# A shared expert's second product in three fp32r matmuls, with GpSimd making the remainders

## Chip, core and metric

The kernel runs on one core of one Trainium2 chip. A core has five engines that run side by side and meet only at semaphores: TensorE (PE in the profile; PEld is its weight load), VectorE (DVE), ScalarE (ACT), GpSimd (POOL) and SyncE (SP), which issues DMAs. Each takes its instructions strictly in the order in which the program gives them. The metric is device time in microseconds (us); lower is better.

## What is computed

Two layers run over 4096 tokens of width 256: softmax attention and a mixture of experts, then linear attention and another mixture of experts. The change lies in the first mixture, in its shared expert:

```python
def relu2(x):
    return jnp.square(jax.nn.relu(x))
...
logits = jnp.einsum('th,eh->te', x.astype(jnp.float32), gate_w)
scores = jax.nn.sigmoid(logits)
...
shared = relu2(x @ shared_up_w.T) @ shared_down_w.T
return (shared + routed).reshape(orig_shape)
```

Every token also gets a choice of 8 of 32 experts from `scores` (two best groups of four, then the eight best experts), and the square roots of their weights are handed to the next stage.

## The kernel before

The program is a sequence of stages, each closed by a barrier over all engines. The change lies in one of them, `front_phase`, which in the profiled execution lasts from about 596 to 801 us of the span. It handles 8 chunks of 512 tokens in a pipeline of ten steps (`STEPS = CHUNKS + 2`). Step i has three chunks in hand: `at_a = i` (attention output transposed and projected), `at_n = i - 1` (normalised rows transposed, gate logits), `at_f = i - 2` (latent projection, shared expert). Nothing reorders the instructions: the `for i in range(STEPS)` loop of each engine is the order.

On PE a full step is: transposes of the attention output (`attended`), the latent product, `inner` 0 and 1, transposes of the normalised rows (`normalised`), `inner` 2 and 3, `projection`, `gates`, `second`, and small transposes of the scores. In steps 5, 7 and 9 two `root_columns` stand among them, which wait for the square roots that DVE finishes. `inner(g, s)` makes a 128x512 block of x @ shared_up for s = 0 to 3. ACT takes each through a Relu into `r` (L1066) and a Square into `su` (L1070). `second(g)` then multiplies the four blocks by `down`, for four tiles of 128 tokens, in float32; the program holds this as 16 matmuls a chunk and the trace shows two passes of each, so 32. DVE adds each tile to X (L1205).

The other products of the stage are already made as "three fp32r products": both operands are split into a high part in the type fp32r and a remainder, and high x high, remainder x high and high x remainder are summed in PSUM. ACT makes the high parts by a copy and DVE the remainders by a subtraction (L1166, L1175 for activations).

DVE also chooses the experts, for two chunks at a time. Its order in a step is: `attended_low` (L1166), `latent_low` (L1171), then in the odd steps from 3 on `group_sums` (12 small additions, maxima and minima, L1212 to L1220, each of which waits for the one before and reads two tensors in SBUF), in steps 5, 7 and 9 also `refined_roots` (L1261 to L1264), then `low` (L1175, which `gates` on PE needs), four `add_projection` (L1181; `projection` on PE may start its third tile only after the first of them), the statistics, and the four `add_second` with the rest of the choice between them. Tensors that lie in PSUM are HP, TR, YO and RT; the rest are in SBUF.

GpSimd has almost nothing to do in this stage: a memset, and the remainders of two weights (L908, L910).

Lines that set the order around the change:

```python
def second(g):
    pe.wait_ge(act_su, (g + 1) * SB)
...
def squares(g, s):
    n = g * SB + s
    act.wait_ge(pe_h, n + 1)
```

Of the kernel before, what the change touches and what calls it, by code (L numbers as in the profile page):

```python
# [16 lines left out]
F32 = mybir.dt.float32  # L17
F32R = mybir.dt.float32r
# [3 lines left out]
ALU = mybir.AluOpType  # L22
ACT = mybir.ActivationFunctionType
AX = mybir.AxisListType

P = 128
D = 256
KD = D // P
# [3 lines left out]
CHUNK = 512  # L32
CHUNKS = T // CHUNK
TPC = CHUNK // P
# [84 lines left out]
def attention_inputs_phase(nc, a, x, X, raw, q_parts, k_parts, v_rows, QR, KR, V, ident, identb, mask_q):  # L119

    R, G8 = 2 * KD, CHUNKS
    with Phase(nc, "inp") as ph:
        WH = ph.sb("WH", [P, KD, 3, D], F32R)
        WL = ph.sb("WL", [P, KD, 3, D], F32R)
        stats = ph.sb("stats", [P, TILES, 6])
# [88 lines left out]
        def _(act):  # L214
# [16 lines left out]
            def make_high(g):  # L231

                if g >= 2:
                    act.wait_ge(projected, (g - 1) * R)
                    act.wait_ge(v_proj, (g - 1) * TPC)
                act.wait_ge(transposed, g + 1)
                nc.scalar.activation(XH[:, g % 2], TR[:], ACT.Copy).then_inc(high_ready, 1)
# [24 lines left out]
            act.wait_ge(w_in, 48)  # L262
            nc.scalar.activation(WH[:], raw[:], ACT.Copy).then_inc(wh_ready, 1)
            make_high(0)
# [21 lines left out]
        def _(dve):  # L286
# [19 lines left out]
            def make_low(g):  # L306

                dve.wait_ge(high_ready, g + 1)
                nc.vector.tensor_tensor(XL[:, g % 2], TR[:], XH[:, g % 2].bitcast(F32), ALU.subtract)\
                    .then_inc(low_ready, 1)  # L310
# [14 lines left out]
            dve.wait_ge(wh_ready, 1)  # L325
            nc.vector.tensor_tensor(WL[:], raw[:], WH[:].bitcast(F32), ALU.subtract).then_inc(wl_ready, 1)
            make_low(0)
# [12 lines left out]
        def _(pe):  # L340
# [10 lines left out]
            def project(g, r):  # L351
# [5 lines left out]
                s = 0  # L357
                for W, xs in ((WH, XH), (WH, XL), (WL, XH)):
                    for k in range(KD):
# [5 lines left out]
            def project_values(g, j):  # L365
# [3 lines left out]
                s = 0  # L369
                for xs, W in ((XH, WH), (XL, WH), (XH, WL)):  # L370
                    for k in range(KD):
# [421 lines left out]
SB = SHARED // P  # L793
NW = LAT + SHARED


def front_phase(nc, a, AO, X, LH, LL, first_w, roots, ident, out, odd, rows):
# [5 lines left out]
    BG = BT * G  # L803
    with Phase(nc, "front") as ph:
        wo = ph.sb("wo", [P, KD, D])
        WOH = ph.sb("WOH", [P, KD, D], F32R)
        WOL = ph.sb("WOL", [P, KD, D], F32R)
        wu = ph.sb("wu", [P, KD, NW])
        WH = ph.sb("WH", [P, KD, NW], F32R)
        WL = ph.sb("WL", [P, KD, NW], F32R)  # L810
        wg = ph.sb("wg", [P, KD, E])
        GH = ph.sb("GH", [P, KD, E], F32R)
        GL = ph.sb("GL", [P, KD, E], F32R)
        down = ph.sb("down", [P, SB, D])
        bias_b = ph.sb("bias", [P, 1, E])
        zero = ph.sb("zero", [SPARE, ROW])
        AH_ = ph.sb("AH", [P, KD, CHUNK], F32R)
# [7 lines left out]
        XH = ph.sb("XH", [P, 2, KD, CHUNK], F32R)  # L825
        XL = ph.sb("XL", [P, 2, KD, CHUNK], F32R)
        r = ph.sb("r", [P, 2, CHUNK])
        su = ph.sb("su", [P, SB, CHUNK])
        scoresT = ph.sb("scoresT", [E, CHUNK])
        scores = ph.sb("scores", [P, 2, BT, E])  # L830
        sb_ = ph.sb("biased", [P, BT, E])
# [23 lines left out]
        YO = ph.ps("YO", [P, 2, CHUNK])  # L855
# [8 lines left out]
            "lines_ready pe_n act_xh dve_xl pe_l act_lh dve_ll pe_h act_r act_su pe_s dve_s")  # L864
        (pe_g, act_sig, pe_sc, act_sc, chain, positive, rooted, roots_ready, pe_ro, act_ro, stored0, stored1) = ph.sems(
            "pe_g act_sig pe_sc act_sc chain positive rooted roots_ready pe_ro act_ro stored0 stored1")
        stored = (stored0, stored1)
        block = ph.block()

# [4 lines left out]
        def tile(g, t):  # L874
            return g * TPC + t
# [28 lines left out]
        @block.gpsimd  # L904
        def _(pool):
            nc.gpsimd.memset(zero[:], 0.0).then_inc(zeroed, 1)
            pool.wait_ge(gh_ready, 1)
            nc.gpsimd.tensor_tensor(GL[:], wg[:], GH[:].bitcast(F32), ALU.subtract).then_inc(gl_ready, 1)  # L908
            pool.wait_ge(wh_ready, 1)
            nc.gpsimd.tensor_tensor(WL[:], wu[:], WH[:].bitcast(F32), ALU.subtract).then_inc(wl_ready, 1)  # L910

        @block.tensor
        def _(pe):
# [24 lines left out]
            def projection(g):  # L938
                pe.wait_ge(dve_al, g + 1)
                pe.wait_ge(wol_ready, 1)  # L940
                for t in range(TPC):
# [6 lines left out]
                    n = 0  # L948
                    for x, W in ((AH_, WOH), (AL_, WOH), (AH_, WOL)):
                        for k in range(KD):  # L950
# [21 lines left out]
            def latent(g):  # L972
                pe.wait_ge(wl_ready, 1)
                pe.wait_ge(act_sig, g + 1)
                product(2, (WH, WL), 0, P, g).then_inc(pe_l, 1)

# [5 lines left out]

            def second(g):
                pe.wait_ge(act_su, (g + 1) * SB)
                pe.wait_ge(down_in, 16)
                for t in range(TPC):
                    if t >= 2:
                        pe.wait_ge(dve_s, tile(g, t - 2) + 1)
                    elif g + 2 < CHUNKS:
                        pe.wait_ge(dve_p, tile(g + 2, t + 2) + 1)  # L990
                    else:
                        pe.wait_ge(dve_s, tile(g - 1, t + 2) + 1)
                    for s in range(SB):
                        ins = nc.tensor.matmul(YO[:, t % 2, 0:D], su[:, s, t * P:(t + 1) * P], down[:, s, :],
                                               start=(s == 0), stop=(s == SB - 1))
                    ins.then_inc(pe_s, 1)

            def roots_made(i):
# [52 lines left out]
        def _(act):  # L1051
# [11 lines left out]
            def squares(g, s):  # L1063
                n = g * SB + s
                act.wait_ge(pe_h, n + 1)
                nc.scalar.activation(r[:, s % 2], HP[:, s % 2], ACT.Relu).then_inc(act_r, 1)  # L1066
                if g >= 1:
                    act.wait_ge(pe_s, tile(g, 0))
                act.wait_ge(act_r, n + 1)
                nc.scalar.activation(su[:, s], r[:, s % 2], ACT.Square).then_inc(act_su, 1)  # L1070

            def high(g):
                act.wait_ge(pe_n, g + 1)
# [40 lines left out]
            act.wait_ge(wo_in, 16)  # L1114
            nc.scalar.activation(WOH[:], wo[:], ACT.Copy).then_inc(woh_ready, 1)
            for i in range(STEPS):
# [11 lines left out]
                if at_f is not None:  # L1128
                    latent_high(at_f)
                    squares(at_f, 0)  # L1130
# [23 lines left out]
        def _(dve):  # L1154
# [112 lines left out]
            dve.wait_ge(woh_ready, 1)  # L1267
            tt(WOL[:], wo[:], WOH[:].bitcast(F32), ALU.subtract).then_inc(wol_ready, 1)
            for i in range(CHUNKS + 1):
# [328 lines left out]
def linear_attention_phase(nc, X, XH, XL, ident, raw, wo_raw, dec_in, w_qkv, w_gate, w_out, rms_w, decays, kdec, bdec,  # L1598
# [9 lines left out]
    with Phase(nc, "lin") as ph:  # L1608
        WH = ph.sb("WH", [P, 4, KD, 2 * DH], F32R)
        WL = ph.sb("WL", [P, 4, KD, 2 * DH], F32R)  # L1610
        WO = ph.sb("WO", [P, 2, D])
        WOH = ph.sb("WOH", [P, 2, D], F32R)
        WOL = ph.sb("WOL", [P, 2, D], F32R)
        rms = ph.sb("rms", [P, H])
# [331 lines left out]
        def _(pe):  # L1946
# [42 lines left out]
            def output(i, g, j):  # L1989
# [3 lines left out]
                for half in range(2):  # L1993
                    pe.wait_ge(dve_acc[half], done(i - 1))
                    for b in range(2):
                        for n, (x, w) in enumerate(((goh, WOH), (goh, WOL), (gol, WOH))):
                            ins = nc.tensor.matmul(OUT[:, half, b, :], x[:, 2 * half + b, :], w[:, j],  # L1997
# [104 lines left out]
        def _(dve):  # L2102
# [8 lines left out]
            def weights_out(load, heads):  # L2111
                dve.wait_ge(wo_in, (load + 1) * 16)
                for j in range(2):
# [3 lines left out]
                    dve.wait_ge(wo_scaled, n)  # L2117
                    nc.vector.tensor_scalar(WOH[:, j], WO[:, j], 1.0, None, ALU.mult).then_inc(woh_ready, 1)
                    dve.wait_ge(woh_ready, n)
                    nc.vector.tensor_tensor(WOL[:, j], WO[:, j], WOH[:, j].bitcast(F32), ALU.subtract)\  # L2120
                        .then_inc(wo_ready, 1)
# [915 lines left out]
```

## Time and profile before

| what | value |
|---|---|
| time, median of 3 runs | 2849.91 us (2849.21 to 2852.32) |
| the profiled execution's own time | 2849.45 us |
| its span, first to last instruction | 2847.1 us |
| mean granted TensorE clock | 0.950 of full speed |
| PE busy | 2624.2 us, 92% of the span |
| DVE / ACT / POOL busy | 1706.1 / 1410.0 / 786.6 us |
| in the stage, 596 to 800 us: PE / DVE / ACT / POOL busy | 177.94 / 118.03 / 113.18 / 3.59 us |

The profiled execution lies 0.46 us below the median. Busy time is an average over stages with different limits; what the change is worth is read inside its stage. The granted clock is the share of TensorE's full 2.4 GHz that the chip lets through: 1.00 is 2.4 GHz, 0.50 is 1.2 GHz.

### The profile page before, as it was taken

Reading aid. Unit: us, or ns where it says so; the run is one execution under the profiler, and the core shown is the slowest. Engines: PE = TensorE matmul, PEld = TensorE weight load, DVE = VectorE, ACT = ScalarE, POOL = GpSimd, SP = SyncE. Lnnn points to the kernel's source line nnn. Section 1 sums busy time; section 2 is a strip of 40 time slices with the busy share of each in tenths; the row PEclk is TensorE's granted clock in tenths of the full one; section 3 lists DMA queues with packets and bytes.
Section 4 is the critical chain, followed back from the end, with each engine's and each line's share of the span. In section 5 each row is a group of like instructions: output and inputs, shape, how many; then the busy total and the mean of one; then the engine's idle time right before and its main releaser. Section 6 shows DMA issues by size and latency. Waiting matters only on the chain. (4 is left out here: it accounts for less than half of the span.)

```text
span 2847.1 us, 49896 instructions
## 1 busy us (share of the span) xinstructions
PE 2624.2 (92%) x17120; PEld 2103.3 (74%) x17120; DVE 1706.1 (60%) x3301; ACT 1410.0 (50%) x2606; POOL 786.6 (28%) x802
## 2 busy tenths in 40 slices
PE   7899999979979999899999999999999999986573
PEld 6444444448758888689998998989899899974452
DVE  7688888726678888665545545454544545567321
ACT  6477777766648878644333333333333333336310
POOL 3521212210052222122222222222222222224574
PEclk9799999989989999899999999999999999997665
DMA  8964645030055545422222222222222222223476
GB/s 253 214 109 63 84 70 81 14 102 3 4 194 179 192 184 189 139 49 50 74 50 59 53 60 49 49 61 51 58 50 66 46 50 61 47 74 124 115 169 125
DMA packets 409864, 260.98 MB, mean 92 GB/s; under 512 B 255904, under 2 KB 372032, under 8 KB 400896
## 3 DMA queue, kind: packets, MB, share of 16 engines
q1 hardware_dynamic: 401392, 243.59, 33.9%
q0 software_dynamic: 8256, 14.52, 3.0%
q8 instruction: 134, 2.20, 0.3%
q14 instruction: 82, 0.67, 0.1%
HBM read 182.09 MB, written 80.14 MB: 92 GB/s over the span
## 5 line engine op out<-in xcount | busy, mean ns | idle before, releaser
L1799 POOL TENSOR_TENSOR lin_o2sum<-lin_o2sum,lin_o 128x512 f32<-128x512 f32 x128 | 184.4, 1440 | 959.3 <-ACT lin_o L1863 959.3
L738 DVE TENSOR_REDUCE score_pm<-score_SM 128x1 f32<-128x512 f32 (+3 forms) x608 | 364.3, 655 | 80.6 <-PE score_SM L598 47.6
L692 ACT ACTIVATE score_PR<-score_SE 128x512 f32<-128x512 f32 (+1 forms) x640 | 309.7, 558 | 106.1 <-PE score_SE L626 102.4
L2136 DVE TENSOR_TENSOR C_acc<-lin_OUT,C_acc 128x512 f32<-128x512 f32 x240 | 165.2, 691 | 231.4 <-PE lin_OUT L1997 229.6
L1953 PE MATMUL lin_PJ<-C_XH,lin_WH 128*128 128x512 f32 x768 | 252.9, 410 | 2.1 <-DVE C_XL L2164 2.1
L1840 ACT ACTIVATE lin_qT<-lin_PJ 128x512 f32<-128x512 f32 x128 | 76.5, 598 | 353.5 <-PE lin_PJ L1953 353.5
L1953 PE MATMUL lin_PJ<-C_XL,lin_WH 128*128 128x512 f32 x768 | 240.7, 395 | 0.0
L598 PE MATMUL score_SM<-A_KR,A_QR 96*128 96x512 bf16 (+3 forms) x768 | 229.7, 340 | 11.7 <-DVEq L81 9.2
L1953 PE MATMUL lin_PJ<-C_XH,lin_WL 128*128 128x512 f32 x768 | 237.4, 390 | 0.0
L1868 ACT ACTIVATE lin_goh<-lin_go 128x512 fp32r<-128x512 f32 x128 | 81.0, 633 | 267.9 <-DVE lin_go L2272 267.9
L626 PE MATMUL score_SE<-A_QR,A_KR 99*128 99x512 bf16 (+3 forms) x768 | 210.4, 330 | 2.0 <-ACT score_PR L692 1.5
L2174 DVE STREAM_TRANSPOSE lin_kblk<-lin_kT 128x512 f32<-128x512 f32 x112 | 79.7, 711 | 214.8 <-ACT lin_kT L1844 214.5
L2063 PE MATMUL lin_O<-lin_sd,lin_v 128*128 128x128 f32 x1024 | 190.8, 276 | 9.8 <-POOL lin_qd L1794 4.2
L1499 ACT ACTIVATE experts_h<-experts_z 128x512 f32<-128x512 f32 x256 | 161.1, 629 | 70.7 <-DVE experts_z L1404 67.2
L1794 POOL TENSOR_TENSOR lin_qd<-lin_qT,lin_dec 128x512 f32<-128x512 f32 x128 | 165.0, 1289 | 72.0 <-DVE lin_dec L2236 72.0
L1404 DVE SCALAR_TENSOR_TENSOR experts_z<-experts_HP,experts_sq 128x512 f32<-128x512 f32 x256 | 173.9, 685 | 17.4 <-PE experts_HP L1536 14.3
L2063 PEld LDWEIGHTS lin_O<-lin_sd,lin_v 128*128 128x128 f32 x1024 | 158.2, 191 | 20.8 <-issue 13.7
L2066 PE MATMUL lin_O<-lin_qd,lin_kv 128*128 128x128 f32 x896 | 173.2, 275 | 0.0
L565 POOL TENSOR_SCALAR_AFFINE_SELECT score_PR<-score_PR 128x512 f32<-128x512 f32 x128 | 79.7, 635 | 333.5 <-ACT score_PR L692 333.5
L1953 PEld LDWEIGHTS lin_PJ<-C_XH,lin_WL 128*128 128x128 f32 x768 | 144.5, 188 | 34.1
L1953 PEld LDWEIGHTS lin_PJ<-C_XL,lin_WH 128*128 128x128 f32 x768 | 144.5, 188 | 34.0
L1411 DVE TENSOR_TENSOR experts_hl<-experts_h,experts_hh 128x512 fp32r<-128x512 f32 x192 | 139.1, 724 | 33.6 <-ACT experts_hh L1500 24.3
(372 smaller groups left out, 6488.7 us busy)
## 6 DMA issues: line engine op xcount, KB each, us to landing
experts_sq<-B_roots SPq DMA_DIRECT2D x64, 1024.0 KB, 4.7
k_turned<-lin_kblk SPq DMA_DIRECT2D x112, 256.0 KB, 2.0
lin_krow<-k_turned SPq DMA_DIRECT2D x448, 64.0 KB, 2.4
A_QR<-q_parts SPq DMA_DIRECT2D x96, 128.0 KB
A_KR<-k_parts SPq DMA_DIRECT2D x96, 128.0 KB
kept_GU<-L_ffn_gate_up_proj SPq DMA_DIRECT2D x48, 192.0 KB
v_rows<-inp_vt SPq DMA_DIRECT2D x32, 256.0 KB, 4.2
A_V<-v_rows SPq DMA_DIRECT2D x16, 512.0 KB
```

What stands on the lines that cost most here:

```text
L598: ins = nc.tensor.matmul(SM[:, count % RING, at:at + nk], QR[0:ROWS_QK, u, h0 + j, t * P:(t + 1) * P], KR[0:ROWS_QK, u, h0 + j, k0:k0 + nk ...
L626: ins = nc.tensor.matmul(SE[:, e % RING, at:at + nq], KR[0:ROWS_ALL, u, h, kt * P:(kt + 1) * P], QR[0:ROWS_ALL, u, h, q:q + nq], start=Tru ...
L692: nc.scalar.activation(PR[:, st % BUFS, h, 0:width], SE[:, e % RING, 0:width], ACT.Exp, scale=SCALE)\
L738: nc.vector.tensor_reduce(pm[:, n % 2, h0:h0 + nh, t, k0 // CHUNK], SM[:, count % RING, 0:nh * nk].rearrange("p (h k) -> p h k", h=nh), AX ...
L1404: nc.vector.scalar_tensor_tensor(z[:, e % 2], HP[:, e % BUFS], 0.0, sq[:, (e // QE) % BUFS, e % QE], ALU.max, ALU.mult).then_inc(dve_z, 1)
L1499: nc.scalar.activation(h[:, e % BUFS], z[:, e % 2], ACT.Square).then_inc(act_h, 1)
L1794: nc.gpsimd.tensor_tensor(qd[:], qT[:, j], dec[:, j, 0:1, :].to_broadcast([P, B4, BLK]), ALU.mult).then_inc(pool_qd, 1)
L1799: nc.gpsimd.tensor_tensor(o2sum[:, c], o2sum[:, c], o2[:], ALU.add).then_inc(pool_sum, 1)
L1953: ins = nc.tensor.matmul(PJ[:, bank], a[:, w, k, j * DH:(j + 1) * DH], x[:, k, :, c, :], start=(n == 0), stop=(n == 3 * KD - 1))
L2063: ins = nc.tensor.matmul(O[:, b, :], v[:, c % 2, b, j * DH:(j + 1) * DH], sd[:, b, :], start=True, stop=(c == 0))
L2066: ins = nc.tensor.matmul(O[:, b, :], kv[:, j, b, :], qd[:, b, :], start=False, stop=True)
L2136: nc.vector.tensor_tensor(dst, OUT[:, half], dst, ALU.add).then_inc(dve_acc[half], 1)
```

## The change

The second product becomes three fp32r products. ACT's Square now writes an fp32r tile, `suh`, as the high part. GpSimd squares `r` once more in float32 (`sq`) and subtracts the high part from it (`sul`), four such pairs a chunk, in the order in which ACT delivers the blocks. GpSimd also splits `down` at the start, into DH and DL. `second` on PE now waits for the last remainder of the chunk. The buffer `r` has two halves, and ACT's Relu now waits until GpSimd has squared the half that it is about to overwrite. Three remainders of weights (WOL, WL, DL) are written over the raw weights that they are made from.

```diff
         wo = ph.sb("wo", [P, KD, D])
+        WOL = nc.alloc_sbuf_tensor_at("front_WOL", [P, KD, D], F32R, offset=nc.sbuf_base - KD * D * 4)
         WOH = ph.sb("WOH", [P, KD, D], F32R)
-        WOL = ph.sb("WOL", [P, KD, D], F32R)
...
         down = ph.sb("down", [P, SB, D])
+        DL = nc.alloc_sbuf_tensor_at("front_DL", [P, SB, D], F32R, offset=nc.sbuf_base - SB * D * 4)
...
-        su = ph.sb("su", [P, SB, CHUNK])
+        sq = ph.sb("sq", [P, 2, CHUNK])
+        suh = ph.sb("suh", [P, SB, CHUNK], F32R)
+        sul = ph.sb("sul", [P, SB, CHUNK], F32R)
+        DH = ph.sb("DH", [P, SB, D], F32R)
...
             nc.gpsimd.tensor_tensor(WL[:], wu[:], WH[:].bitcast(F32), ALU.subtract).then_inc(wl_ready, 1)
+            pool.wait_ge(down_in, 16)
+            nc.gpsimd.tensor_scalar(DH[:], down[:], 1.0, None, ALU.mult).then_inc(dh_ready, 1)
+            pool.wait_ge(dh_ready, 1)
+            nc.gpsimd.tensor_tensor(DL[:], down[:], DH[:].bitcast(F32), ALU.subtract).then_inc(dl_ready, 1)
+            for g in range(CHUNKS):
+                for s in range(SB):
+                    n = g * SB + s
+                    pool.wait_ge(act_r, n + 1)
+                    if n >= 2:
+                        pool.wait_ge(pool_sul, n - 1)
+                    nc.gpsimd.tensor_tensor(sq[:, s % 2], r[:, s % 2], r[:, s % 2], ALU.mult).then_inc(pool_sq, 1)
+                    pool.wait_ge(pool_sq, n + 1)
+                    pool.wait_ge(act_su, n + 1)
+                    if g >= 1:
+                        pool.wait_ge(pe_s, g * TPC)
+                    nc.gpsimd.tensor_tensor(sul[:, s], sq[:, s % 2], suh[:, s].bitcast(F32), ALU.subtract)\
+                        .then_inc(pool_sul, 1)
...
             def second(g):
                 pe.wait_ge(act_su, (g + 1) * SB)
-                pe.wait_ge(down_in, 16)
+                pe.wait_ge(pool_sul, (g + 1) * SB)
+                pe.wait_ge(dl_ready, 1)
...
-                    for s in range(SB):
-                        ins = nc.tensor.matmul(YO[:, t % 2, 0:D], su[:, s, t * P:(t + 1) * P], down[:, s, :],
-                                               start=(s == 0), stop=(s == SB - 1))
+                    n = 0
+                    for x, W in ((suh, DH), (sul, DH), (suh, DL)):
+                        for s in range(SB):
+                            ins = nc.tensor.matmul(YO[:, t % 2, 0:D], x[:, s, t * P:(t + 1) * P], W[:, s, :],
+                                                   start=(n == 0), stop=(n == 3 * SB - 1))
+                            n += 1
...
                 act.wait_ge(pe_h, n + 1)
+                if n >= 2:
+                    act.wait_ge(pool_sq, n - 1)
                 nc.scalar.activation(r[:, s % 2], HP[:, s % 2], ACT.Relu).then_inc(act_r, 1)
...
-                nc.scalar.activation(su[:, s], r[:, s % 2], ACT.Square).then_inc(act_su, 1)
+                nc.scalar.activation(suh[:, s], r[:, s % 2], ACT.Square).then_inc(act_su, 1)
```

On GpSimd, from the start of the stage to the end of its stream there, the program before holds these rows (the two ahead of the stage's end are the weights' remainders; L57 and L59 are the barrier, L1430 is the next stage):

```order
L906 MEMSET front_zero 96x304
L908 TENSOR_TENSOR front_GL<-front_wg,front_GH 128x64
L910 TENSOR_TENSOR front_WL<-front_wu,front_WH 128x1280
L57 UNCONDITIONAL_BRANCH
L59 ISA
L1430 UNCONDITIONAL_BRANCH
```

and the changed program these at the same place, of which the last two come 32 times in turn, four pairs for each chunk:

```order
L911 MEMSET front_zero 96x304
L913 TENSOR_TENSOR front_GL<-front_wg,front_GH 128x64
L915 TENSOR_TENSOR front_WL<-front_wu,front_WH 128x1280
L917 TENSOR_SCALAR front_DH<-front_down 128x1024
L919 TENSOR_TENSOR front_DL<-front_down,front_DH 128x1024
L926 TENSOR_TENSOR front_sq<-front_r 128x512
L931 TENSOR_TENSOR front_sul<-front_sq,front_suh 128x512
```

So GpSimd gains 66 instructions, and 64 of them lie in the steady part of the stage, where it had none.

On PE, at the end of step 2 (gate logits, then the second product of the first chunk, then the transposes of the scores), before:

```order
L960 MATMUL front_HP<-front_XH,front_GH 32x512 x2
L960 MATMUL front_HP<-front_XL,front_GH 32x512 x2
L960 MATMUL front_HP<-front_XH,front_GL 32x512 x2
L994 MATMUL front_YO<-front_down,front_su 128x256 x16
L1009 MATMUL front_RT<-ident,front_scoresT 128x32 x4
```

and now, where the three L1019 rows stand once for each of the four tiles ahead of L1035:

```order
L982 MATMUL front_HP<-front_XH,front_GH 32x512 x2
L982 MATMUL front_HP<-front_XL,front_GH 32x512 x2
L982 MATMUL front_HP<-front_XH,front_GL 32x512 x2
L1019 MATMUL front_YO<-front_DH,front_suh 128x256 x4
L1019 MATMUL front_YO<-front_DH,front_sul 128x256 x4
L1019 MATMUL front_YO<-front_DL,front_suh 128x256 x4
```

The 16 float32 matmuls of a chunk have become 48 fp32r ones at the same place. No instruction of DVE or ACT has moved.

## Rows read from the trace of the kernel before

**Rows 1.** Timeline, PE, step 4: start us, duration us, instruction, count.

```profile
674.57 0.40 PE L951 MATMUL front_YO<-front_WOH,front_AH 128*128 128x256 f32 x2
...
677.47 0.62 PE L960 MATMUL front_HP<-front_XH,front_GH 128*32 128x512 f32 x2
...
678.86 7.07 PE L994 MATMUL front_YO<-front_down,front_su 128*128 128x256 f32 x32
```

**Rows 2.** Instructions by line: count, ns shortest/median/longest, first and last start us.

```profile
L1438 POOL TENSOR_TENSOR experts_hl<-experts_h,experts_hh x64: 1275/1297/1306, 818.7 to 1177.5; 128x512 fp32r<-128x512 f32 x64
L1448 POOL TENSOR_SCALAR B_W1H<-B_wraw x4: 1490/1714/1936, 821.6 to 841.7; 128x512 fp32r<-128x512 f32 x4
L2216 DVE SCALAR_TENSOR_TENSOR C_acc<-C_acc,C_rs,D_x_first x24: 473/478/1499, 2497.5 to 2556.9; 128x256 f32<-128x256 f32 x24
L2757 DVE TENSOR_SCALAR rank_B<-rank_lo x64: 195/198/585, 2599.9 to 2652.8; 128x192 bf16<-128x192 bf16 x64
```

**Rows 3.** Timeline, POOL, in the next stage, where its instructions follow closely.

```profile
825.88 1.31 POOL L1438 TENSOR_TENSOR experts_hl<-experts_h,experts_hh 128x512 fp32r<-128x512 f32 x1
827.13 1.73 POOL L1457 TENSOR_TENSOR B_W1L<-B_wraw,B_W1H 128x512 fp32r<-128x512 f32 x1
828.83 1.94 POOL L1448 TENSOR_SCALAR B_W2H<-B_wraw 128x512 fp32r<-128x512 f32 x1
830.85 1.52 POOL L1457 TENSOR_TENSOR B_W2L<-B_wraw,B_W2H 128x512 fp32r<-128x512 f32 x1
```

**Rows 4.** Timeline, DVE, at the same moment.

```profile
826.35 1.38 DVE L1411 TENSOR_TENSOR experts_hl<-experts_h,experts_hh 128x512 fp32r<-128x512 f32 x1 [0.70 <-PE experts_Y L1551]
```

**Rows 5.** Timeline, step 3, ACT, DVE, PE; in brackets idle before, and its releaser.

```profile
649.24 0.60 ACT L1066 ACTIVATE front_r<-front_HP 128x512 f32<-128x512 f32 x1 [0.80 <-PE front_HP L960]
...
649.23 0.41 DVE L1212 TENSOR_TENSOR front_biased<-front_scores,front_bias 128x256 f32<-128x256 f32 x1
...
652.97 1.23 DVE L1175 TENSOR_TENSOR front_XL<-front_TR,front_XH 128x1024 fp32r<-128x1024 f32 x1 [0.51 <-ACT front_XH L1076]
655.02 0.42 DVE L1181 TENSOR_TENSOR X<-front_YO,X 128x256 f32<-128x256 f32 x1 [0.82 <-PE front_YO L951]
...
658.41 1.89 PE L994 MATMUL front_YO<-front_down,front_su 128*128 128x256 f32 x8
```

**Rows 6.** Timeline, step 5, DVE and PE.

```profile
696.12 0.43 DVE L1264 SCALAR_TENSOR_TENSOR front_root<-front_inv,front_left 128x256 f32<-128x256 f32 x1
...
696.60 0.61 PE L1018 MATMUL front_RT<-ident,front_root 128*32 128x128 f32 x4 [1.44 <-DVE front_root L1264]
```

**Rows 7.** Timeline, step 8, ACT and PE.

```profile
755.60 0.60 ACT L1066 ACTIVATE front_r<-front_HP 128x512 f32<-128x512 f32 x1 [0.80 <-PE front_HP L960]
...
762.05 2.21 PE L994 MATMUL front_YO<-front_down,front_su 128*128 128x256 f32 x9
```

**Rows 8.** Timeline, step 9, ACT, PE and DVE.

```profile
772.60 0.60 ACT L1066 ACTIVATE front_r<-front_HP 128x512 f32<-128x512 f32 x1 [0.80 <-PE front_HP L960]
...
780.75 2.54 PE L994 MATMUL front_YO<-front_down,front_su 128*128 128x256 f32 x6
...
784.18 0.42 DVE L1205 TENSOR_TENSOR X<-front_YO,X 128x256 f32<-128x256 f32 x1 [5.30 <-PE front_YO L994]
```

**Rows 9.** Timeline, start of the stage, POOL and DVE.

```profile
603.69 2.92 POOL L910 TENSOR_TENSOR front_WL<-front_wu,front_WH 128x1280 fp32r<-128x1280 f32 x1 [0.83 <-ACT front_WH L1127]
...
610.02 0.16 DVE L1199 SCALAR_TENSOR_TENSOR front_shift<-front_mv,front_rstd 128x4 f32<-128x4 f32 x1
```

**Rows 10.** Windows, PE: window us, length, PE busy (count), granted clock, DMA share, GB/s.

```profile
610.00:611.00 1.00, 0.00 (x0) 0.66 1.02 310
...
618.00:619.00 1.00, 1.00 (x6) 0.50 1.06 346
620.00:621.00 1.00, 1.00 (x9) 0.72 0.75 232
687.07:709.99 22.92, 21.48 (x123) 1.00 0.03 7
```

More of the change, by code:

```diff
@@ L805, in front_phase @@
         wo = ph.sb("wo", [P, KD, D])
+        WOL = nc.alloc_sbuf_tensor_at("front_WOL", [P, KD, D], F32R, offset=nc.sbuf_base - KD * D * 4)
         WOH = ph.sb("WOH", [P, KD, D], F32R)
-        WOL = ph.sb("WOL", [P, KD, D], F32R)
         wu = ph.sb("wu", [P, KD, NW])
+        WL = nc.alloc_sbuf_tensor_at("front_WL", [P, KD, NW], F32R, offset=nc.sbuf_base - KD * NW * 4)
         WH = ph.sb("WH", [P, KD, NW], F32R)
-        WL = ph.sb("WL", [P, KD, NW], F32R)
         wg = ph.sb("wg", [P, KD, E])
@@ L866, in front_phase @@
             "pe_g act_sig pe_sc act_sc chain positive rooted roots_ready pe_ro act_ro stored0 stored1")
+        (pool_sq, pool_sul, dh_ready, dl_ready) = ph.sems("pool_sq pool_sul dh_ready dl_ready")
         stored = (stored0, stored1)
```

## Prediction, made before the changed kernel was run

> **What bounds the stage now.** I looked first at the windows of the stage (the table above): PE is busy for nearly nine tenths of it, POOL for 3.6 us. The timeline of PE then shows why: in a step without roots one matmul follows the other. [rows 1] give the two prices of this change. The second product of a chunk is 32 passes in 7.07 us, of which the last 0.07 is its drain: 7.0 us. The projection just ahead is already three fp32r products with the same 128x256 tiles, and its 24 matmuls run from 674.57 to 677.47: 0.121 us each. The timelines of ACT and DVE show what stands ahead of PE's waits ([rows 5] to [rows 8]), and the next stage shows what GpSimd work costs there ([rows 2 to 4]).
>
> **What the change saves.** 48 matmuls at 0.121 us are 5.8 us; at the pace without the one hitch in that row (0.117) 5.6. I take 5.7, so 1.3 us less per chunk, 10 us for eight, if PE never waits. Both forms have a row of the same tile and type, so I give no chance to the matmuls not becoming faster.
>
> **What GpSimd must do in a chunk, and when it is ready.** Eight instructions of 128x512, each with two inputs in SBUF. The subtraction to fp32r is the operation of L1438: 1.30 us in 64 cases [rows 2]; the square has no row, and I give it the same. An independent successor starts 1.25 us after its predecessor (825.88 to 827.13), one that waits for it 0.08 us after its end (828.83 + 1.94 to 830.85) [rows 3]. A pair is 1.30 + 0.08 + 1.25 = 2.63 us, the four 10.5. They start 0.1 us behind the first Relu. In step 3 that Relu ends at 649.84, so the last remainder is there at 660.4, while PE reaches `second` at 658.41 [rows 5]: a new wait of 2.1 us with the handover. Against 1.3 saved that is +0.8 in a step of this kind. Behind the waiting `second` stand, on PE, the score transposes and the whole next step, so nothing fills the wait. The added wait on ACT (Relu 2 for the first square, Relu 3 for the second) is covered: the second square is done some 4 us after the first Relu's end, about when Relu 3 comes up.
>
> Steps 2, 4 and 6 have no group sums: +0.8 each, **+2.4**. Step 8 has no projection, so the way from Relu to `second` is shorter: Relu ends at 756.20, the last remainder comes at 766.9, `second` was ready at 762.05 [rows 7]: 4.8 - 1.3 = +3.5. PE stands still for 4.8 us there, and the clock can fall: [rows 10] show it falling between 610 and 611 while PE has nothing to do, still at half with PE wholly busy at 618, full again between 620 and 621. How long it stays low here I bound by 0 and 6 us, a loss of 0 to 3 us (half the time spent at half speed), and take 1.5: **+5.0**.
>
> **What GpSimd does to VectorE.** This is the larger part. In [rows 4] a DVE subtraction that reads two SBUF tensors begins at 826.35, while POOL's subtraction runs from 825.88 to 827.19; it lasts 1.38 us and ends 0.54 after POOL's. POOL's next one then takes 1.73 instead of 1.30 [rows 3]. L2216 does the same with 256 columns: 0.478 in the median, 1.499 behind a POOL instruction, and narrow L2757 reaches 0.585 where 0.198 is usual [rows 2]. So the two take turns by whole instructions, and a short DVE instruction can wait for a long POOL one.
>
> In the odd steps from 3 the group sums are twelve short DVE instructions, every one with two SBUF inputs, and they begin at 649.23, with the first Relu; before, they are over 0.51 us ahead of L1175, at 652.46 [rows 5]. Two get through before POOL's first square at 649.95. From there I let each POOL instruction hold up one of the ten that are left: POOL's eight end between 660.4 (their own pace) and 661.9 (a part of the 0.43 us by which 827.13 was stretched), and DVE finishes the last two by 660.9 to 662.4: 8.4 to 9.9 us late. If in the 0.08 us gaps inside POOL's pairs a second short one slips through, it is about 6.5. I take **8.0 us**.
>
> - Step 3: L1175 and the first add of the projection come later by 8.0 less the idle time ahead of them, 0.51 and 0.82 [rows 5]: PE's third projection tile waits 6.7 us. `second` then finds its remainders ready. 6.7 - 1.3 + 2 (clock, 0 to 3) = **+7.4**.
> - Steps 5 and 7: behind the group sums stand the refined roots, and PE already waits 1.44 us for the last of them (it ends at 696.55, PE goes on at 696.60) [rows 6]. All 8.0 us go on the path: 8.0 - 1.3 + 2 = +8.7 each, **+17.4**.
> - Step 9: the same chain ahead of `second`, +8.0. The first tile was added 3.43 us after `second` began [rows 8]; at half clock twelve matmuls of 0.24 take 2.9, so 0.4 is gained, and behind it DVE's end of the choice sets the pace as before: **+7.6**.
> - Start: POOL's WL ends at 606.61; DH of 128x1024 is two L1448 of 1.49, to 609.6; DL reads two tensors and takes some 2.4 (0.82 of WL's 2.92) to 612.0. DVE's L1199 at 610.02 [rows 9] reads two as well and is on the path to the first normalised rows: **+1.9** (0 if it slips ahead).
>
> ACT's Square and the in-place remainders cost nothing: the same instructions on the same engines with another type or address.
>
> **Sum.** 2.4 + 5.0 + 7.4 + 17.4 + 7.6 + 1.9 = +41.7 us on the profiled execution's 2849.45, which lies 0.46 below the median: **2891 us**, 1.5% slower. Bounds: 6.5 instead of 8.0 us in four steps takes 6 off, no fall of the clock 7.5, no hold at the start 1.9; together 2876. With 9.9 us and 3 us of clock in the four steps it is 2904.
>
> **A rule beside the rows.** The rows show the turns for instructions of 512 and 256 columns and one narrow form, none for a chain of 32 to 128 columns. The Trainium skill, page "SBUF — State Buffer", section "Who interferes with whom", says that a VectorE instruction with two SBUF inputs and a GpSimd instruction that reads SBUF exclude each other for the whole instruction, and that the order of issue decides, not the shape. By that rule the short ones wait like the long ones and the sum is the one above; if only wide ones waited, it would be rival A's. The trace agrees as far as [rows 4] go: an end 0.54 us behind the end of POOL's instruction.
>
> **Rivals.**
> A. *The short DVE instructions are not held up.* Then only GpSimd's length counts: steps 2, 3, 4, 6 +0.8 each, 5 and 7 -1.3 each (the wait for the roots and their transposes covers the remainders), 8 +5.0, 9: Relu ends at 773.20, remainder 783.9 against 780.75 [rows 8], so +3.1, less 1.2 for a shorter first tile. 3.2 - 2.6 + 5.0 + 1.9 = +7.5: **2857**. For it: DVE loses nothing to GpSimd in this stage before, since GpSimd does nothing there. Against it: [rows 2], L2757. Chance 0.10.
> B. *Faster.* GpSimd's chain fits ahead of `second`, and DVE isn't held up. That takes (658.41 - 649.94) / 4 = 2.1 us a pair instead of 2.63, that is a square of at most 0.8 us. Then seven or eight times 1.3 are gained: **2840**. Only a square that reads its one tile once could be that short; L1448, with one input, takes 1.49 at best [rows 2]. Chance 0.04.
> C. *Worse.* The clock falls at each new wait, also the 2.1 us ones, and stays low for 6 us each time: 3 us in each of seven steps instead of 7.5 in all (+13.5), and with the long hold of 9.9 (+7.6): **2905 to 2912**. Against it: step 5, with its wait of 1.44 us, was at full clock throughout, the last of [rows 10]. Chance 0.09.
>
> **How the numbers follow.** Forecast 0.77 (its own range 2876 to 2904), A 0.10, B 0.04, C 0.09. The range 2864 to 2908 takes in the forecast and the lower half of C, and leaves out A, B and the rest of C, some 0.19. No change I call within 0.2% (5.7 us, what a measurement of this kernel can tell): that holds a small part of A. Faster 0.04, same 0.04, slower 0.92.
>
> **What would show it.** In the profile after: the second product of a chunk in 5.6 to 5.8 us; POOL's squares and remainders at 1.3 us, longer in steps 3, 5, 7 and 9; the group sums stretched from 3.2 us to some 11, each short instruction lasting up to 1.3 us; PE idle 6 to 8 us for L1181's successor in step 3 and for the roots in 5, 7 and 9, about 2 us ahead of `second` in 2, 4, 6 and near 5 in 8; a granted clock of 0.50 behind the long waits. The prediction is wrong if the group sums keep their 0.2 us a piece (then A), or if POOL's pairs take 2.1 us (then B).

## The result and the profile after

The change makes the kernel slower: 2884.68 us (median of 4 runs, 2883.47 to 2886.29) against 2849.56 us (4 runs, 2847.51 to 2852.32). The ratio is 1.012, 95% interval 1.0107 to 1.0132, that is 30 to 38 us. The forecast was 2891 us with a range of 2864 to 2908. The profiled execution has a span of 2883.8 us, 36.7 more than before. VectorE is busy for 1737.4 us, 31.3 more, although it has no new instruction; GpSimd for 864.7 us, 78.1 more; TensorE for 2625.7 us, 1.5 more.

On PE, ACT and DVE line numbers have moved by 22 to 28: GpSimd's square is now L926 and its remainder L931, `second` L1019, the group sums L1240 to L1248, `low` L1203, `add_projection` L1209, the shift L1227, the last line of the refined roots L1292, `root_columns` L1044.

Where the time went is read best step by step. A step is measured here on TensorE from the score transposes of the step before to its own; the first interval runs from the stage's first transposes through steps 0 and 1, the last one ends at the last root transposes. Every entry is the difference of two starts in the timeline of TensorE, in us; the runs with a number are the experiments below. Their ratios are against the kernel before, run again beside them; one execution each of runs 1, 5 and 7 took 3783 to 5199 us and stands in no ratio.

| kernel | 0-1 | 2 | 3 | 4 | 5 | 6 | 7 | 8 | 9 | sum |
|---|---|---|---|---|---|---|---|---|---|---|
| before | 27.16 | 21.40 | 20.47 | 20.45 | 22.92 | 20.43 | 22.93 | 17.01 | 29.14 | 201.91 |
| after | 28.61 | 21.54 | 27.63 | 20.45 | 30.51 | 20.47 | 30.63 | 21.13 | 34.98 | 235.95 |
| 1 products only | 28.84 | 20.17 | 19.19 | 19.19 | 21.71 | 19.23 | 21.70 | 15.79 | 27.36 | 193.18 |
| 2 remainders unread | 28.80 | 20.17 | 26.54 | 19.23 | 30.49 | 19.22 | 31.18 | 15.82 | 34.67 | 226.12 |
| 3 one input | 28.46 | 20.15 | 19.22 | 19.18 | 23.90 | 19.20 | 22.43 | 16.07 | 29.33 | 197.94 |
| 4 ACT squares | 28.00 | 20.45 | 19.76 | 19.55 | 27.73 | 19.57 | 26.51 | 18.70 | 31.47 | 211.74 |
| 5 ACT, behind | 26.87 | 20.17 | 19.20 | 19.18 | 21.71 | 19.18 | 21.66 | 17.39 | 30.52 | 195.88 |
| 6 behind | 28.64 | 21.54 | 24.55 | 20.46 | 27.73 | 20.48 | 27.71 | 21.13 | 36.38 | 228.62 |
| 7 ACT, behind, tail | 27.32 | 20.19 | 19.19 | 19.19 | 21.71 | 19.22 | 21.72 | 17.76 | 29.75 | 196.05 |
| 8 narrow | 28.59 | 20.17 | 19.77 | 19.21 | 24.77 | 19.19 | 24.96 | 16.26 | 30.76 | 203.68 |

The stage is 34.0 us longer after the change, nearly the whole difference. Steps 2, 4 and 6 are as long as before; steps 3, 5, 7 and 9 hold 28.3 of the 34.0, step 8 4.1, the start 1.5.

GpSimd's two lines over the whole stage (count, shortest, median and longest ns), and its timeline in step 3 (start, duration):

```profile
L926 POOL TENSOR_TENSOR front_sq<-front_r x32: 1033/1040/1123, 633.4 to 811.5; 128x512 f32<-128x512 f32 x32
L931 POOL TENSOR_TENSOR front_sul<-front_sq,front_suh x32: 1260/1286/1330, 634.5 to 812.6; 128x512 fp32r<-128x512 f32 x32
```

```profile
653.83 1.04 POOL L926 TENSOR_TENSOR front_sq<-front_r 128x512 f32<-128x512 f32 x1 [10.91 <-ACT front_r L1094]
654.95 1.29 POOL L931 TENSOR_TENSOR front_sul<-front_sq,front_suh 128x512 fp32r<-128x512 f32 x1
656.19 1.04 POOL L926 TENSOR_TENSOR front_sq<-front_r 128x512 f32<-128x512 f32 x1
...
662.01 1.32 POOL L931 TENSOR_TENSOR front_sul<-front_sq,front_suh 128x512 fp32r<-128x512 f32 x1
```

The remainder costs what [rows 2] gave for L1438. The square, which reads one tensor twice, takes 1.04 us and not 1.30. Eight instructions last from 653.83 to 663.33, 9.5 us. Beside them, VectorE's group sums of the same step:

```profile
653.16 0.42 DVE L1240 TENSOR_TENSOR front_biased<-front_scores,front_bias 128x256 f32<-128x256 f32 x1
653.61 0.29 DVE L1241 TENSOR_TENSOR front_hi<-front_biased 128x128 f32<-128x128 f32 x1
653.94 1.08 DVE L1242 TENSOR_TENSOR front_lo<-front_biased 128x128 f32<-128x128 f32 x1
655.05 1.26 DVE L1244 TENSOR_TENSOR front_hi<-front_hi 128x64 f32<-128x64 f32 x1
656.35 0.96 DVE L1245 TENSOR_TENSOR front_t<-front_hi 128x64 f32<-128x64 f32 x1
657.34 1.34 DVE L1246 TENSOR_TENSOR front_u<-front_lo 128x64 f32<-128x64 f32 x1
658.72 0.96 DVE L1247 TENSOR_TENSOR front_lo<-front_t,front_u 128x64 f32<-128x64 f32 x1
659.72 1.27 DVE L1244 TENSOR_TENSOR front_hi<-front_hi 128x32 f32<-128x32 f32 x1
661.02 0.96 DVE L1245 TENSOR_TENSOR front_t<-front_hi 128x32 f32<-128x32 f32 x1
662.02 0.19 DVE L1246 TENSOR_TENSOR front_u<-front_lo 128x32 f32<-128x32 f32 x1
662.25 1.14 DVE L1247 TENSOR_TENSOR front_lo<-front_t,front_u 128x32 f32<-128x32 f32 x1
663.42 0.19 DVE L1248 TENSOR_TENSOR front_gs<-front_hi,front_lo 128x32 f32<-128x32 f32 x1
```

Read the two columns side by side. Two of the twelve finish or start ahead of GpSimd's first square. Each of the next seven, whatever its width, ends within 0.2 us of the end of a GpSimd instruction (655.02 beside 654.87, 656.31 beside 656.24, 657.31 beside 657.23). One slips into a gap (0.19), and the one behind it (1.14) is held like the seven, so that each of GpSimd's eight instructions holds up one of VectorE's. The last ends at 663.61, 0.28 behind GpSimd's last; the twelve take 10.45 us instead of 3.2 [rows 5]. That is 7.2 us late.

What TensorE sees of it, in steps 3, 5, 8 and 9 (in brackets its idle time just before):

```profile
648.87 0.43 PE L1035 MATMUL front_RT<-ident,front_scoresT 32*128 32x32 f32 x4
...
665.25 0.80 PE L973 MATMUL front_YO<-front_WOH,front_AH 128*128 128x256 f32 x2 [5.66 <-DVE X L1209]
...
676.50 0.43 PE L1035 MATMUL front_RT<-ident,front_scoresT 32*128 32x32 f32 x4
...
714.91 1.03 PE L1044 MATMUL front_RT<-ident,front_root 128*32 128x128 f32 x4 [8.65 <-DVE front_root L1292]
...
792.31 0.71 PE L1019 MATMUL front_YO<-front_DH,front_suh 128*128 128x256 f32 x4 [3.69 <-issue]
...
815.15 1.04 PE L1044 MATMUL front_RT<-ident,front_root 128*32 128x128 f32 x4 [6.75 <-DVE front_root L1292]
```

In step 5 TensorE waits 8.65 us for the roots where it waited 1.44 [rows 6]; in step 3 it waits 5.66 us for the first add of the projection. "issue" at 792.31 stands for GpSimd's last remainder, which ended at 792.21. Windows of TensorE show the granted clock (column PEclk) behind these waits:

```profile
643.00:649.00 6.00, 5.99 (x50) 1.00 0.01 3
666.00:670.00 4.00, 4.00 (x16) 0.50 0.01 4
672.00:676.00 4.00, 4.00 (x36) 1.00 0.00 0
715.00:718.00 3.00, 3.00 (x15) 0.50 0.09 22
719.00:727.00 8.00, 8.00 (x65) 1.00 0.05 11
794.00:797.00 3.00, 3.00 (x16) 0.50 0.00 0
```

TensorE is busy throughout in all six. Behind the waits of 5.66, 8.65 and 3.69 us it runs at half clock (1.2 GHz) for a while, behind the last of them only from 1.5 us after the restart; in step 2 (first row), behind a wait of 1.13 us, at 2.4 GHz throughout.

### The profile page after: what moved, and what is told of

It reads as the page before. It is cut to its first block and busy times, and to the rows that moved or that the text cites. A ratio compares the mean times of both kernels' runs of the same rounds, so it can differ in the third digit from the quotient of the medians.

```text
span 2883.8 us, 50318 instructions
## 1 busy us (share of the span) xinstructions
PE 2625.7 (91%) x17248; PEld 2110.3 (73%) x17248; DVE 1737.4 (60%) x3301; ACT 1410.2 (49%) x2606; POOL 864.7 (30%) x868
```

## Experiments

**1. The three products without GpSimd.**

```diff
-            for g in range(CHUNKS):
-                for s in range(SB):
...
-                if n >= 2:
-                    act.wait_ge(pool_sq, n - 1)
...
-                    for x, W in ((suh, DH), (sul, DH), (suh, DL)):
+                    for x, W in ((suh, DH), (suh, DH), (suh, DL)):
```

> The high part stands in for the remainder in the second of the three products, and GpSimd makes no squares or remainders in the eight steps; the 48 fp32r matmuls, the weight splits and the start stay. Theory (GpSimd's chain is the whole loss): a chunk's second product at 5.7-5.8 us, each of steps 2 to 9 shorter than before by about 1.2, the start still 1.8 us late: 2849.6 - 9.6 + 1.8 = 2842 us (2840 to 2845). Rival (the split product or the new buffers cost something by themselves): 2850 or more.

Measured: 2842.47 us, ratio 0.9969 (0.9958 to 0.998). Steps 2 to 8 are each 1.20 to 1.28 us shorter, step 9 1.78 (there TensorE ran at half clock from about 781 to 784 us before the change, and does not here), the start 1.7 longer. The theory's number, to half a microsecond. So the matmuls give what the rows promised, and the new buffers and the split weights cost nothing in the steps.

**2. GpSimd's chain runs, TensorE ignores it.**

```diff
-                pe.wait_ge(pool_sul, (g + 1) * SB)
...
-                    for x, W in ((suh, DH), (sul, DH), (suh, DL)):
+                    for x, W in ((suh, DH), (suh, DH), (suh, DL)):
```

(ScalarE's Square waits for the remainder of the chunk before, so that the buffers stay safe; it never has to.)

> GpSimd's chain as changed, but TensorE neither waits for the remainders nor reads them (the high part stands in). Theory (what costs is VectorE held up by GpSimd, not TensorE's wait for the remainders): group sums still end some 7 us late, steps 3, 5, 7 and 9 still +7.2, +7.6, +7.6, +5.8, steps 2, 4, 6 and 8 at -1.2 each, start +1.8: 2849.6 + 25 = 2875 us (2871 to 2879). Rival (TensorE's wait for GpSimd's last remainder is the loss): 2842, as without the chain.

Measured: 2874.24 us, ratio 1.0079 (1.0059 to 1.01), one below the expected 2875. Against run 1 nothing is added but the chain, and the odd steps grow by 7.35, 8.78, 9.48 and 7.31 us, while 2, 4, 6 and 8 stay as they were there. TensorE does not use a single remainder, and ScalarE never waits for GpSimd here, so this part of the loss reaches TensorE through VectorE. In step 3:

```profile
662.57 0.80 PE L973 MATMUL front_YO<-front_WOH,front_AH 128*128 128x256 f32 x2 [5.67 <-DVE X L1209]
```

Of the 42.8 us in the stage between run 1 and the change 32.9 are here. Of the other 9.8 TensorE's own wait for the remainders, with the half clock behind it in step 8, makes 9.1 (5.3 in step 8, 1.2 to 1.4 each in 2, 4 and 6); in step 3 the wait is the same 5.67 us, and 1.1 us come from the clock, at half for 3.2 us of work here and for 5.6 after the change.

**3. The same, with GpSimd reading one tensor.**

```diff
-                    nc.gpsimd.tensor_tensor(sq[:, s % 2], r[:, s % 2], r[:, s % 2], ALU.mult).then_inc(pool_sq, 1)
+                    nc.gpsimd.tensor_scalar(sq[:, s % 2], r[:, s % 2], 1.0, None, ALU.mult).then_inc(pool_sq, 1)
...
-                    nc.gpsimd.tensor_tensor(sul[:, s], sq[:, s % 2], suh[:, s].bitcast(F32), ALU.subtract)\
+                    nc.gpsimd.tensor_scalar(sul[:, s], sq[:, s % 2], 1.0, None, ALU.mult)\
```

> As the run before, but GpSimd's eight instructions a chunk read one tensor each (a copy by multiplying with 1.0 in place of square and subtraction); nobody reads what they make. Theory (GpSimd and VectorE exclude each other only when both read two SBUF tensors): the twelve short VectorE instructions keep 0.2 to 0.4 us, group sums 3.2 us: 2842 us (2840 to 2846), though GpSimd is busy for longer, some 12 us a chunk. Rival (any long GpSimd instruction on SBUF holds VectorE's two-input ones): as with the chain unread or worse, 2875 to 2885.

Measured: 2847.36 us, ratio 0.9988 (0.9978 to 0.9998). GpSimd now works for 12.2 to 12.4 us a chunk, longer than in run 2, and 28 of run 2's 33 us are gone. The groups of VectorE between 627 and 798 us (behind the count: busy us, mean ns, idle before), first of the kernel after the change (steps 3, 5, 7), then of this run (also 9), and GpSimd's line here (shortest, median, longest ns):

```profile
L1242 DVE TENSOR_TENSOR front_lo<-front_biased 128x128 f32<-128x128 f32 x3 | 3.2, 1077 | 0.1
L1246 DVE TENSOR_TENSOR front_u<-front_lo 128x64 f32<-128x64 f32 x3 | 4.0, 1332 | 0.1
L1244 DVE TENSOR_TENSOR front_hi<-front_hi 128x32 f32<-128x32 f32 x3 | 3.8, 1271 | 0.1
```

```profile
L1242 DVE TENSOR_TENSOR front_lo<-front_biased 128x128 f32<-128x128 f32 x4 | 2.2, 560 | 0.1
L1246 DVE TENSOR_TENSOR front_u<-front_lo 128x64 f32<-128x64 f32 x4 | 0.9, 226 | 0.1
L1244 DVE TENSOR_TENSOR front_hi<-front_hi 128x32 f32<-128x32 f32 x4 | 1.6, 408 | 0.1
```

```profile
L926 POOL TENSOR_SCALAR front_sq<-front_r x32: 1482/1490/1703, 631.1 to 778.6; 128x512 f32<-128x512 f32 x32
```

So it is GpSimd's TENSOR_TENSOR, with two inputs, that holds VectorE up to its end; the run changes the operation together with the number of inputs, so it can't tell these two apart. On VectorE's side two inputs are not needed: at the start, where DL (two inputs) still runs, from 609.13 to 611.47, a TENSOR_SCALAR that usually takes 0.17 us is held until 0.02 us behind it:

```profile
609.54 1.95 DVE L1221 TENSOR_SCALAR front_std<-front_mv 128x4 f32<-128x4 f32 x1
```

The expectation was still 1.4 us too low at its upper end. A short instruction that begins just behind the start of one of GpSimd's copies lasts some 0.3 us longer (L1242 usually 0.29, here 0.56 in the mean), and in steps 5 and 7 the wait for the roots grows from 1.44 to 2.20 us. In step 5 the clock then falls to half (about 695.8 to 699.1), which costs some 1.4 us more; in step 7, behind the same wait, it stays at 1.00. In step 9 it falls too (about 778 to 781). The page "SBUF — State Buffer" of the Trainium skill, section "Who interferes with whom", lets every GpSimd instruction that reads SBUF exclude such a VectorE instruction to its end. For two inputs the trace agrees; for one input it does so only in part: the two-input instructions that were held ended 0.65 to 0.89 us after the start of a copy, and none waited for the whole 1.49.

**4. Half as many GpSimd instructions.** ScalarE makes the float32 square.

```diff
-                    nc.gpsimd.tensor_tensor(sq[:, s % 2], r[:, s % 2], r[:, s % 2], ALU.mult).then_inc(pool_sq, 1)
+                    pool.wait_ge(act_sq, n + 1)
...
                 nc.scalar.activation(suh[:, s], r[:, s % 2], ACT.Square).then_inc(act_su, 1)
+                nc.scalar.activation(sq[:, s], r[:, s % 2], ACT.Square).then_inc(act_sq, 1)
```

> ScalarE makes the float32 square as well (one more Square a block, 0.63 us), GpSimd only subtracts: four instructions a chunk instead of eight; the result is whole. Theory (each GpSimd instruction of two inputs holds up VectorE once): group sums 3 to 4 us late instead of 7.2, so step 3 +2, 5 and 7 +2.4 each, 9 +2; 2, 4 and 6 near 0 (the last subtraction ends some 1 us behind TensorE), 8 +0.8, start +1.8: 2849.6 + 11 = 2861 us (2854 to 2868). Rival (the delay does not follow the number of GpSimd's instructions): above 2872.

Measured: 2861.04 us, ratio 1.0036 (1.0025 to 1.0047). The sum is right by luck, its terms are not: step 3 is 0.7 us shorter than before (expected +2), steps 2, 4 and 6 0.9 shorter (0), but 5 and 7 are 4.8 and 3.6 longer (2.4 each), step 8 is 1.7 longer (0.8) and the start 0.8 (1.8). ScalarE's row of three instructions a block brings GpSimd's subtractions later and spreads them. In step 3 two of them meet the group sums, and the other two find nothing to hold up; in step 5 two meet the group sums and two the refined roots:

```profile
692.07 1.18 DVE L1238 TENSOR_TENSOR front_hi<-front_hi 128x32 f32<-128x32 f32 x1
...
693.96 1.24 DVE L1242 TENSOR_TENSOR front_gs<-front_hi,front_lo 128x32 f32<-128x32 f32 x1
695.23 1.75 DVE L1283 RECIPROCAL front_inv<-front_root 128x256 f32<-128x256 f32 x1
697.02 1.03 DVE L1284 TENSOR_TENSOR front_inv<-front_inv,front_w 128x256 f32<-128x256 f32 x1
...
698.54 1.37 DVE L1286 SCALAR_TENSOR_TENSOR front_root<-front_inv,front_left 128x256 f32<-128x256 f32 x1
```

Each of GpSimd's four costs one VectorE instruction 0.6 to 1.05 us; the RECIPROCAL, with one input, keeps its 1.75. Together they make the wait for the roots 5.03 us instead of 1.44; behind it the clock is at half, which adds some 2.5 us in step 5 and 1.2 in step 7. VectorE's delay follows the count of encounters, not the count of instructions.

**5. The same, placed behind VectorE's two-input work.**

```diff
+            pool.wait_ge(scale_ready, 1)
             nc.gpsimd.tensor_scalar(DH[:], down[:], 1.0, None, ALU.mult).then_inc(dh_ready, 1)
...
+                if g == 1:
+                    pool.wait_ge(chain, 12)
+                elif g % 2:
+                    pool.wait_ge(roots_ready, g // 2)
...
-                    for x, W in ((suh, DH), (sul, DH), (suh, DL)):
+                    for x, W in ((suh, DH), (suh, DL), (sul, DH)):
                         for s in range(SB):
+                            if x is sul:
+                                pe.wait_ge(pool_sul, g * SB + s + 1)
```

> ScalarE makes the float32 square and GpSimd only subtracts, as in the run with four instructions; in addition GpSimd starts its subtractions of steps 3, 5, 7 and 9 only behind VectorE's group sums (3) or refined roots (5, 7, 9), makes the down-weight's parts behind the first shift, and TensorE multiplies the remainders last, waiting for one block at a time. The result is whole. Theory (only the overlap of two-input instructions of GpSimd and VectorE costs): steps 2 to 7 at -1.2 to -0.9 each, step 8 +0.7 (ScalarE is 2.9 us behind TensorE there, the eight matmuls put ahead give 1.0 back, 1.2 saved), step 9 +0.5, start 0: 2849.6 - 6 = 2843.5 us (2841 to 2847). Rival (GpSimd also holds VectorE's adds, statistics and remainders, which read PSUM or one tensor): the odd steps stay longer than before, 2850 or more.

Measured: 2846.24 us, ratio 0.9987 (0.9978 to 0.9995), that is 1.4 to 6.3 us faster than before. In the stage 6.03 us are gained, in sum as worked out: steps 2 to 7 are as short as in run 1, the start is back (26.87), step 8 is +0.4 (expected +0.7), step 9 +1.4 (+0.5). The median shows 3.7 of it; the kernel before alone spreads over 6.4 us in these runs, and the interval holds 6.0. The profiled execution itself, 2849.24 us, was no faster than that of the kernel before, 2849.45: what its stage gained, other stages lost in this one execution. The row on which step 5 rested is the old one again, with GpSimd now behind it:

```profile
694.42 0.61 PE L1043 MATMUL front_RT<-ident,front_root 128*32 128x128 f32 x4 [1.44 <-DVE front_root L1292]
...
694.44 5.05 POOL L929 TENSOR_TENSOR front_sul<-front_sq,front_suh 128x512 fp32r<-128x512 f32 x4 [16.36 <-DVE front_root L1292]
```

**6. The change itself, only placed behind.** The four lines on `chain` and `roots_ready` of run 5 alone.

> As changed, with GpSimd's eight instructions a chunk, but in steps 3, 5, 7 and 9 they start only behind VectorE's group sums (3) or refined roots (5, 7, 9). The result is whole. Theory (the loss in odd steps is the overlap, not GpSimd's length): VectorE's chains keep their old length and TensorE waits for the remainders instead: step 3 +2.3 (chain to 661.9 against 658.4, 1.2 saved), 5 and 7 +2.8 each (706.0 against 702.0), 9 +6, the others as changed: 2849.6 + 20 = 2869 us (2864 to 2875). Rival (the loss follows how long GpSimd works in a step, wherever it stands): 2885 as changed.

Measured: 2876.7 us, ratio 1.0092 (1.0075 to 1.011). That is 8 us better than the change, but outside both expectations. The mechanism is there: the group sums take 3.2 us again, and TensorE waits 3.57 us for the remainders where 3.5 was expected. What was left out is the clock and, in steps 5, 7 and 9, ScalarE: its Relu now waits for GpSimd's late squares (16.0 us in all), and the root copy behind it makes TensorE wait 0.56 us in step 5, 0.57 in step 7 and 4.82 in step 9. The clock in step 3 (start, duration, idle before; then windows with the clock):

```profile
664.17 0.71 PE L1023 MATMUL front_YO<-front_DH,front_suh 128*128 128x256 f32 x4 [3.57 <-issue]
```

```profile
660.70:664.00 3.30, 0.00 (x0) 1.00 0.00 0
664.20:665.20 1.00, 1.00 (x8) 1.00 0.07 16
666.00:668.50 2.50, 2.50 (x13) 0.50 0.00 0
669.50:671.00 1.50, 1.50 (x15) 1.00 0.00 0
```

TensorE starts again at full clock and falls to half 1.5 us later, for some 3.4 us (665.7 to 669.1). That costs 1.7 us in step 3: 3.57 + 1.7 - 1.2 = 4.1, as measured.

**7. The tail of run 5 relieved.** VectorE makes chunk 6's remainders and two of its squares; in step 9 ScalarE's float32 squares come later.

```diff
+                if at_f == CHUNKS - 2:
+                    remainders(at_f)
                 if at_f is not None:
                     add_second(at_f, 0)
```

> As the run in which GpSimd's subtractions stand behind VectorE's two-input work, with two edits at the end of the stage: in step 8 VectorE makes all four remainders and the squares of blocks 2 and 3, in step 9 ScalarE makes its float32 squares later, behind the next block's Relu and the first root copy. The result is whole. Theory (in step 8 ScalarE's row of three instructions a block is what TensorE waits for, in step 9 the root copy queued behind the squares): step 8 from 17.39 to 16.1-16.4 us, step 9 from 30.52 to 29.5, the rest unchanged: 2849.8 - 8 = 2842 us (2839.5 to 2845). Rival (these waits only change places, since VectorE's two-input instructions or the clock take them back): steps 8 and 9 within 0.5 us of that run, 2844.

Measured: 2845.86 us, ratio 0.9986 (0.9977 to 0.9995), no better than run 5. Step 8 is 0.4 longer than there: VectorE's last subtraction begins at 758.50 and lasts 0.69, and TensorE waits 0.95 us for it, because `low` (1.23 us) and five more instructions stand ahead of it. Step 9 is 0.8 shorter. In step 8 the wait changed its engine, as the rival said; step 9 came near the theory's 29.5.

**8. GpSimd's instructions cut into four.** As run 2, with 128 columns each.

```diff
-                    nc.gpsimd.tensor_tensor(sq[:, s % 2], r[:, s % 2], r[:, s % 2], ALU.mult).then_inc(pool_sq, 1)
+                    for c in range(0, CHUNK, P):
+                        ins = nc.gpsimd.tensor_tensor(sq[:, s % 2, c:c + P], r[:, s % 2, c:c + P],
+                                                      r[:, s % 2, c:c + P], ALU.mult)
+                    ins.then_inc(pool_sq, 1)
```

> As the run whose remainders nobody reads, but each of GpSimd's eight instructions a chunk is cut into four of 128 columns (32 instructions); TensorE doesn't wait for them and the high part stands in for the remainder. GpSimd works longer for it, an estimated 11 to 14 us a chunk (from 0.32 us for 128x64 and 1.04 to 1.29 for 128x512). Theory (turns by whole instructions: a VectorE instruction waits for the one GpSimd instruction under way): no short VectorE instruction longer than 0.7 us, group sums 1.5 to 5 us late instead of 7, steps 3, 5, 7 and 9 at +1 to +5 each: 2860 us (2855 to 2867). Rival (GpSimd keeps VectorE out for as long as it works, whatever the size of its instructions): group sums 9 us late or more, 2875 to 2885.

Measured: 2853.12 us, ratio 1.0013 (1.0003 to 1.0023): 21 us less than run 2, though GpSimd is busy for some 13 us a chunk instead of 9.5. Some of the group sums of step 3, and GpSimd's square over the stage:

```profile
652.20 0.31 DVE L1249 TENSOR_TENSOR front_hi<-front_hi 128x64 f32<-128x64 f32 x1
652.54 0.33 DVE L1250 TENSOR_TENSOR front_t<-front_hi 128x64 f32<-128x64 f32 x1
652.89 0.32 DVE L1251 TENSOR_TENSOR front_u<-front_lo 128x64 f32<-128x64 f32 x1
653.25 0.51 DVE L1252 TENSOR_TENSOR front_lo<-front_t,front_u 128x64 f32<-128x64 f32 x1
```

```profile
L927 POOL TENSOR_TENSOR front_sq<-front_r x128: 390/401/578, 632.6 to 786.4; 128x128 f32<-128x128 f32 x128
```

No instruction of the group sums lasts longer than 0.51 us, and they are 1.5 us late (4.77 instead of 3.24). VectorE is held for the one GpSimd instruction under way and not for GpSimd's work as a whole. The total is 2 us below the expected range; the wait per instruction is 0.1 to 0.3 us, less than a piece of 0.40 to 0.46.

## Why the prediction was right

The forecast's mechanism holds in its main parts: runs 1 and 2 separate the matmuls, VectorE's hold-up and TensorE's own wait, run 3 ties the hold-up to GpSimd's two-input instructions, run 8 to the single instruction. Rival A (short instructions not held up, 2857) is refuted by run 2 and the rows of step 3. Rival B (the chain fits) needed a square of 0.8 us; it takes 1.04. Rival C (the clock falls at each wait) is not seen in steps 2, 4 and 6, where TensorE waits 1.0 to 1.1 us and the clock stays at 1.00.

The sum was 41.7 us, the stage shows 34.0. Term by term, forecast and measured:

- **The matmuls**, -1.3 a chunk: -1.20 to -1.28 in steps 2 to 8 (run 1).
- **The square, mis-sized.** "I give it the same" as L1438, 1.30 us: 1.04. Four of them make the chain 1.0 us shorter, 9.5 instead of 10.5, and most of the misses below are this one.
- **Steps 2, 4, 6**, +2.4: +0.2. The new wait is 1.0 to 1.1 us instead of 2.1 and is paid by the shorter product.
- **Step 8**, +5.0: +4.1. Wait 3.69 instead of 4.8, clock some 1.7 instead of 1.5 (half from 793.8 to 797.2).
- **The group sums**, 8.0 us late: 7.2. Eight short instructions each waited for one of GpSimd's, as assumed, and the end follows GpSimd's end, 1.0 us earlier than worked out.
- **Step 3**, +7.4: +7.2. The wait is 5.66 instead of 6.7, but half clock lasts from 665.25 to about 670.9 and costs some 2.8 where 2 was taken: two misses that cancel, so the closeness of this term is luck.
- **Steps 5 and 7**, +17.4: +15.3. The wait for the roots grows by 7.21 in step 5 instead of 8.0; the clock costs about 1.8.
- **Step 9**, +7.6: +5.8. The roots come 5.7 us late, not 8.0. GpSimd's second square waits 0.46 us for the second Relu, behind which ScalarE has put the root's square root and its table; in that gap VectorE passes two short instructions. The prediction assumed an unbroken chain here.
- **The start**, +1.9: +1.5. The shift lasts 1.93 us instead of 0.16 and ends 0.02 us behind GpSimd's DL. DH took 2.77 us, not the assumed 3.0, but the shift came while DL was running all the same:

```profile
612.20 2.34 POOL L919 TENSOR_TENSOR front_DL<-front_down,front_DH 128x1024 fp32r<-128x1024 f32 x1
...
612.63 1.93 DVE L1227 SCALAR_TENSOR_TENSOR front_shift<-front_mv,front_rstd 128x4 f32<-128x4 f32 x1
```

Run 5 puts DL behind the shift, and the start is 26.87 us instead of 28.61.

What stays open is the clock's part. In steps 2 to 8 of these runs it fell behind every wait of 3.25 us (run 8) and more and behind none of up to 1.93 (run 4). Behind 2.20 us it fell in step 5 of run 3 and not in step 7. In step 3 it was at half for 6.8 us both in run 2 (659.0 to 665.8 us) and after the change (664.1 to 670.9), but it fell 2.1 us into the wait in the one and 4.5 us into the same wait in the other, so that TensorE worked at half clock for 3.2 us and for 5.6. The rows do not show why it falls at one moment or another, or not at all.

## What to carry to other kernels

A second engine that looks idle is not free if its instructions take turns at SBUF with a chain of short instructions on a busy one: read from the trace what each pair of operations does to each other, and place the long two-input GpSimd work beside VectorE instructions that kept their time here (those that read PSUM, the statistics, RECIPROCAL), or cut it into short pieces. Compare a chain with the moment at which its consumer arrives, not with that engine's idle share. Here the same product gains 6 us in its stage or loses 34, by where the four subtractions of a chunk stand and who makes the square.

## What the runs showed of the hardware

- GpSimd's square, which reads one tile as both inputs, takes 1.04 us for 128x512, its subtraction of two tiles 1.29 (0.40 and 0.46 for 128x128).
- Two inputs are not what it takes on VectorE's side: the one-input TENSOR_SCALAR L1275 lasts 1.0 us in the mean beside GpSimd's two-input chain (last row below), where 0.29 was usual. Nor are GpSimd's one-input instructions harmless to it: at the start L1221 lasts 0.35 us instead of 0.17 and ends 0.02 us behind GpSimd's one-input DH. RECIPROCAL, the statistics and the instructions that read PSUM kept their durations. The section of the Trainium skill named above counts TENSOR_SCALAR among the operations that can take the shared pair of ports; these rows agree.
- The clock can fall after TensorE is at work again: in run 6 it granted full speed for 1.5 us behind a wait of 3.57 us, then half for 3.4 us; step 8 after the change shows the same behind 3.69 us.

```profile
L1275 DVE TENSOR_SCALAR front_left<-front_left 128x256 f32<-128x256 f32 x3 | 3.0, 996 | 0.1
```
